# A graph network on sorted edges: groups of 17 tiles for 16, a setup in another order, and the Q table ahead of the P table

### Which function is being tuned?

```python
def hgnn_layer(x, W, b, src, dst, w):
    h = hyp_linear(x, W, b)
    msg = logmap0(h)[src] * w[:, None]
    agg = segment_sum(msg, dst, num_segments=n_nodes)
    return hyp_act(proj(expmap0(agg)))

def _L1_gnn_ref(x, edge_index, W1, b1, W2, b2):
    edge_features = concatenate([x[src], x[dst]], axis=-1)
    h = relu(edge_features @ W1 + b1)
    edge_out = h @ W2 + b2
    agg = segment_sum(edge_out, dst, num_segments=n)
    return agg / clip(counts, 1.0)[:, None]

h = maximum(_layernorm(x), 0.0)
x = x + _L0_gnn_ref(h, ...)        # two hgnn_layers
h = maximum(_layernorm(x), 0.0)
x = x + _L1_gnn_ref(h, ...)
```

### What does the change do?

48 groups of 2176 edges, the setup reordered, Q before P.

A group has 17 tiles. The ranks are kept in rows of 18, so that the one-hot by rank has an even innermost size; its last column is padding. Slots (128 a bucket), buckets (25) and windows (72 nodes) stay the same, and so do the blocks of the adjacency and the matmuls of the last pass per group. Padding edges now have sources spread over all nodes. In the setup GpSimd and ScalarE compute the source buckets and fields of the edge table, and VectorE does the layer norm before what is left of it. In the last pass Q is computed ahead of P and stored by quads of blocks, and the one-hots of the first group are built ahead of both.

```diff
-GT = 16
+GT = 17
+GTP = GT + GT % 2
-OWN = 2048.0
+OWN = 4096.0
...
-        S1 = [carve(GT * NS // 2, bf16).rearrange("p (s t) -> p s t", t=GT) for _ in range(2)]
+        S1 = [carve(GTP * NS // 2, bf16).rearrange("p (s t) -> p s t", t=GTP) for _ in range(2)]
...
+            pool.wait_ge(src_cast, 1)
+            pool.tensor_scalar(u[1], u[0], -float(NB // 2), 1.0 / NB, ALU.add, ALU.mult).then_inc(src_step, 1)
+            pool.wait_ge(src_step, 1)
+            pool.tensor_scalar(u[1], u[1], WHOLE, None, ALU.add).then_inc(src_step, 1)
+            pool.wait_ge(src_step, 2)
+            pool.tensor_scalar(u[1], u[1], WHOLE, None, ALU.subtract).then_inc(src_step, 1)
+            pool.wait_ge(src_step, 3)
+            pool.tensor_scalar(u[2], u[1], float(NB), None, ALU.mult).then_inc(src_step, 1)
+            pool.wait_ge(src_step, 4)
+            pool.tensor_tensor(u[0], u[0], u[2], ALU.subtract).then_inc(src_set, 1)
...
+            sc.wait_ge(src_in, 16)
+            nc.scalar.activation(u[0], srcI, ACT.Copy).then_inc(src_cast, 1)
+            sc.wait_ge(dst_in, 16)
+            nc.scalar.activation(dstT[:, :], dstI, ACT.Copy).then_inc(dst_set, 1)
+            sc.wait_ge(w_in, 16)
+            nc.scalar.activation(fieldT[:, :, 2, :], twice(wT[:, :]), ACT.Copy).then_inc(w_first, 1)
...
+            sc.wait_ge(src_set, 1)
+            nc.scalar.activation(fieldT[:, :, 0, :], twice(u[1]), ACT.Copy).then_inc(fields_set, 1)
+            sc.wait_ge(off_set, 1)
+            nc.scalar.activation(fieldT[:, :, 1, :], twice(offT[:, :]), ACT.Copy, bias=1.0).then_inc(fields_set, 1)
...
-            link(ve.tensor_copy(u[0], srcI))
-            ts(ui, u[0], 1.0 / NB, ALU.mult)
...
-            ts(bktT, twice(u[0]), -1.0, ALU.add)
-
+            ve.wait_ge(x_in, 32)
+            layer_norm(A[:, :, :], x_sb[:, :, :])
+            ve.sem_inc(norm_in, 1)
+            ask_square()
+
+            ve.wait_ge(w_first, 1)
+            ve.tensor_tensor(u[3], wT[:, :], fieldT[:, :, 2, 0], ALU.subtract).then_inc(rest_set, 1)
+            ve.wait_ge(src_set, 1)
+            link(ve.tensor_copy(bktT, twice(u[0])))
...
                 nc.vector.tensor_tensor(S1[k], slot_of,
-                                        rankT[:, bass.ds(g * GT, GT)].unsqueeze(1).broadcast_to([128, NS, GT]),
+                                        rankT[:, bass.ds(g * GTP, GTP)].unsqueeze(1).broadcast_to([128, NS, GTP]),
                                         ALU.is_equal).then_inc(slot1_set, 1)
...
             with sp.If(fast == 1):
-                sp.wait_ge(q3_set, len(QUADS))
...
-                    sp.dma_start(d, s).then_inc(q_stored, 16)
-                sp.wait_ge(q_stored, 32)
+                for c, bs in enumerate(QUADS):
+                    sp.wait_ge(q3_set, c + 1)
+                    b = slice(bs[0], bs[-1] + 1)
...
+                        sp.dma_start(d, s).then_inc(q_stored, 16)
+                sp.wait_ge(q_stored, 32 * len(QUADS))
...
             for c, bs in enumerate(QUADS):
                 pe.wait_ge(ht_quad, len(QUADS) + c + 1)
                 for i, b in enumerate(bs):
+                    last = mm(pq_ps[c][:, i, :], HT[:, b, :], W1b[:, :], start=True, stop=True)
+                last.then_inc(q_ps, 1)
+            for c, bs in enumerate(QUADS):
+                pe.wait_ge(q_read, c + 1)
+                for i, b in enumerate(bs):
                     last = mm(pq_ps[c][:, i, :], HT[0:F, b, :], W1a[:, :], start=True, stop=True)
                 last.then_inc(p_ps, 1)
...
-        ("x", inputs["x"]), ("src", tiles(inputs["src"], 0)), ("dst", tiles(inputs["dst"], -1)),
+        ("x", inputs["x"]), ("src", tiles(inputs["src"], np.arange(TILES * TE - E) % N)), ("dst", tiles(inputs["dst"], -1)),
```

More of the change, by code:

```diff
@@ L25 @@
 DB = EB // 2
-TURNS, TAIL = divmod(NG, 2)
+TURNS = (NG - 1) // 2
 CHUNKS = [range(b, min(b + CB, NB)) for b in range(0, NB, CB)]
@@ L36 @@
 EIGHTS = [range(b, min(b + 8, NB)) for b in range(0, NB, 8)]
-OWN = 2048.0
+OWN = 4096.0
+WHOLE = 12582912.0
 assert OWN >= GE
@@ L154, in gnn_kernel @@
         bktT = carve(TILES, bf16).rearrange("p (t d) -> p t d", d=2)
-        rankT = carve(TILES // 2, bf16)
-        slot_of = carve(NS * GT // 2, bf16).rearrange("p (s t) -> p s t", t=GT)
+        rankT = carve((NG + AHEAD) * GTP // 2, bf16)
+        slot_of = carve(NS * GTP // 2, bf16).rearrange("p (s t) -> p s t", t=GTP)
         minus = carve(64, bf16)[0:1, :]
@@ L172, in gnn_kernel @@
         end = at[0]
+        RQ = carve(NB * HID, parts=PN).rearrange("p (b h) -> p b h", h=HID)
+        OT0 = [carve(NB * NS // 2, parts=HR) for _ in range(2)]
         OTd = [[v.bitcast(bf16).rearrange("p (b s) -> p b s", s=NS) for v in pair] for pair in (
-            (A[0:HR, :, :].rearrange("p b f -> p (b f)"), aggTw[0:HR, 0:NB * NS // 2]),
+            OT0,
             (HTw[0:HR, 0:NB * NS // 2], HTw[0:HR, NB * NS // 2:NB * NS]))]
@@ L184, in gnn_kernel @@
         RP = QF
-        G = GP[0][:, 0:GT // 2, :].rearrange("p t (a f) -> p (t a) f", a=2)
+        G = GP[0][:, 0:GTP // 2, :].rearrange("p t (a f) -> p (t a) f", a=2)[:, 0:GT, :]
         M = H0.rearrange("p t h -> p (t h)")[:, 0:GT * (F + 1)].rearrange("p (t f) -> p t f", t=GT)
@@ L216, in gnn_kernel @@
         sums_ps = [PS[0:PN, o:o + NB * F].rearrange("p (b f) -> p b f", b=NB) for o in (2048, 2048 - F)]
-        edges_in, x_in, weights_in = sem("edges_in"), sem("x_in"), sem("weights_in")
+        x_in, dst_in, src_in, w_in, weights_in = (sem(n) for n in ("x_in", "dst_in", "src_in", "w_in", "weights_in"))
+        dst_set, src_cast, src_step, src_set = (sem(n) for n in ("dst_set", "src_cast", "src_step", "src_set"))
+        off_set, w_first, rest_set, w_second, fields_set = (sem(n) for n in (
+            "off_set", "w_first", "rest_set", "w_second", "fields_set"))
+        flag_set = sem("flag_set")
         consts_set = sem("consts_set")
@@ L235, in gnn_kernel @@
         self_ps, self_set = sem("self_ps"), sem("self_set")
+        squares_read = sem("squares_read")
         fin_ps, fin_set, out_stored = sem("fin_ps"), sem("fin_set"), sem("out_stored")
@@ L289, in groups @@
                 body(2 * j + 2, 0, j + 1)
+            if NG % 2 == 0:
+                body(NG - 1, 1, PAIRS)
         def turns(eng, body):
@@ L299, in turns @@
                 body(2 * j + 1, 1)
-            if TAIL:
-                body(NG - 1, 0)
+            for g in range(2 * TURNS, NG):
+                body(g, g % 2)
         def is_last(g):
@@ L330, in _, with by_sixteens @@
         def _(sp):
-            sp.dma_start(x_sb[:, :, :], x.rearrange("(p b) f -> p b f", b=NB)).then_inc(x_in, 16)
-            for t, d in ((dstI, dst_t), (srcI, src_t), (wT[:, :], w_t)):
-                sp.dma_start(t, d[:, :]).then_inc(edges_in, 16)
+            def by_sixteens(dest, source):
+                return [(dest[ps], source[ps]) for ps in (slice(0, 112), slice(112, PN))]
+            for d, s in by_sixteens(x_sb, x.rearrange("(p b) f -> p b f", b=NB)):
+                sp.dma_start(d, s).then_inc(x_in, 16)
+            sp.dma_start(srcI, src_t[:, :]).then_inc(src_in, 16)
+            sp.dma_start(dstI, dst_t[:, :]).then_inc(dst_in, 16)
+            sp.dma_start(wT[:, :], w_t[:, :]).then_inc(w_in, 16)
             sp.dma_start(yb[:, 0, :], b0.partition_broadcast(128)).then_inc(weights_in, 16)
@@ L390, in _, with load_sources @@
                         second_groups(sp, load_blocks)
-            def by_sixteens(dest, source):
-                return [(dest[ps], source[ps]) for ps in (slice(0, 112), slice(112, PN))]
-            def load_rows(g):
+            def load_sources(g):
                 row = slot_d[bass.ds(g, 1), :].rearrange("g s -> (g s)")
@@ L398, in load_rows, with load_destinations @@
                 sp.dma_start(src_bc, row[0:NB * NS].partition_broadcast(128)).then_inc(bc_in, 16)
+            def load_destinations(g):
+                row = slot_d[bass.ds(g, 1), :].rearrange("g s -> (g s)")
                 sp.wait_ge(s_spread_set, nth(g - 1))
                 sp.dma_start(dst_bc, row[EB * NS:(EB + NB) * NS].partition_broadcast(112)).then_inc(bc_in, 16)
-            sp.wait_ge(norm_in, 3)
             with sp.If(fast == 1):
-                load_rows(0)
+                sp.wait_ge(squares_read, 1)
+                load_sources(0)
+                sp.wait_ge(norm_in, 2)
+                load_destinations(0)
             with sp.If(fast == 0):
@@ L428, in load_next @@
                 if not is_last(g):
-                    load_rows(g + 1)
+                    load_sources(g + 1)
+                    load_destinations(g + 1)
                     load_window(g + 1, 1 - k)
             with sp.If(fast == 1):
-                sp.wait_ge(q3_set, len(QUADS))
-                for d, s in by_sixteens(q_d[0:N, :].rearrange("(p b) f -> p (b f)", b=NB),
-                                        Q3.rearrange("p b c f -> p (b c f)")):
-                    sp.dma_start(d, s).then_inc(q_stored, 16)
```

(131 more changed lines are left out.)

30 lines of the change are left out of this document (3 added, 27 removed).

### What does the profiler show before the change?

How to read it: one execution, slowest core, us unless ns; L and a number is a source line. 1 busy time by engine, 2 the same in 40 slices (tenths; PEclk the granted TensorE clock), 3 DMA queues, 4 the chain that set the end, 5 groups by cost and what they waited for, 6 DMA issues and landing times.

```text
span 1321.3 us, 56695 instructions
## 1 busy us (share of the span) xinstructions
PE 1126.4 (85%) x23735; PEld 1047.7 (79%) x23735; DVE 888.8 (67%) x1218; ACT 620.4 (47%) x1784; POOL 10.8 (1%) x20
## 2 busy tenths in 40 slices
PE   0228999988888888469997769999999999999998
PEld 0217877777777777368996569999999999999997
DVE  5879999999999998464555735554444554444552
ACT  0127888888888887300001633333333333333331
POOL 1000000000000000100000000000000000000000
PEclk9958999999999999779997779999999999999999
DMA  2002222222222222459980164444544444444440
GB/s 73 1 0 88 113 113 113 113 113 113 113 113 113 113 113 112 171 201 360 365 336 1 57 207 151 145 149 159 164 153 145 145 145 156 164 161 146 145 145 25
DMA packets 46842, 182.07 MB, mean 138 GB/s; under 512 B 20418, under 2 KB 20619, under 8 KB 46674
## 3 DMA queue, kind: packets, MB, share of 16 engines
q1 hardware_dynamic: 46798, 181.46, 38.3%
HBM read 130.49 MB, written 50.95 MB: 137 GB/s over the span
## 4 chain that ended last, share of the span: by engine, by line
PE 57%; DVE 26%; ACT 7%; issue 6%; DVEq 3%; DMA 2%; SPq 0%; ACTq 0%
PE PS L1370 17%; PE PS L1383 13%; PE PS L1372 11%; PE PS L1252 7%; DVE arena L915 5%; ACT arena L555 4%; DVE arena L878 3%; DVE arena L892 3%; DVE arena L900 3%; PE PS L1237 3%; PE PS L1280 2%; DVEq L322 1%; DVE arena L887 1%; DMA wT<-in_weight 1%; PE PS L1328 1%
## 5 line engine op out<-in xcount | busy, mean ns | idle before, releaser
L1370 PE MATMUL PS<-arena 125*128 125x128 bf16 x3825 | 366.9, 219 | 14.0 <-DMA arena<-q_table 13.5
L646 ACT ACTIVATE arena<-PS 128x512 f32<-128x512 f32 (+1 forms) x357 | 191.4, 551 | 347.0 <-PE PS L1372 347.0
L1370 PEld LDWEIGHTS PS<-arena 125*128 125x128 bf16 x3825 | 266.4, 97 | 18.2 <-issue 14.4
L1135 DVE TENSOR_TENSOR arena<-ramp,slot_dst 128x1800 f32<-128x1800 f32 x51 | 103.7, 2033 | 262.5 <-PE PS L1383 262.5
L1252 PE MATMUL PS<-arena,A 125*64 125x72 f32 x5100 | 189.8, 229 | 61.5 <-DVE aggTw L926 32.8
L1252 PEld LDWEIGHTS PS<-arena,A 125*64 125x64 f32 x5100 | 174.8, 138 | 71.9 <-DVE A L783 27.0
L555 ACT ACTIVATE arena<-arena 128x72 bf16<-128x72 bf16 x918 | 230.5, 343 | 1.5 <-DVE arena L900 1.5
L1372 PE MATMUL PS<-arena,HTw 108*128 108x128 bf16 x1250 | 173.0, 219 | 0.0
L1383 PE MATMUL PS<-arena 128*64 128x72 f32 x5100 | 170.6, 227 | 0.4 <-DVE RT L1146 0.4
L1383 PEld LDWEIGHTS PS<-arena 128*64 128x64 f32 x5100 | 163.1, 137 | 5.8 <-DVE RT L1146 0.6
L1372 PE MATMUL PS<-arena,A 108*128 108x128 bf16 x650 | 144.6, 222 | 0.0
(11 more groups left out here) (182 smaller groups left out, 1205.7 us busy)
## 6 DMA issues: line engine op xcount, KB each, us to landing
adjacency<-arena SPq DMA_DIRECT2D x51, 900.0 KB, 3.6
arena<-adjacency SPq DMA_DIRECT2D x51, 900.0 KB, 5.9
Bw<-slot_rows SPq DMA_DIRECT2D x51, 800.0 KB, 4.3
Cw<-slot_rows SPq DMA_DIRECT2D x51, 700.0 KB, 5.0
arena<-q_table SPq DMA_DIRECT2D x153, 18.0 KB
q_table<-arena SPq DMA_DIRECT2D x1, 2100.0 KB
slot_rows<-slot_row SPq DMA_DIRECT2D x52, 13.0 KB
x_sb<-in_x SPq DMA_DIRECT2D x1, 781.2 KB
```

Of the source, the lines that this page charges most:

```text
L646: nc.scalar.activation(Hs[k][:, bs[0]:bs[-1] + 1, :], ts_ps[(k + q) % 2][:, 0:len(bs), :], ACT.Relu)\
L1135: nc.vector.tensor_tensor(Os[k], ramp[:, 1:1 + W].unsqueeze(1).broadcast_to([128, NB, W]), slot_dst[:, bass.ds(g, 1), :].rearrange("p g b ...
L1370: mm(ps, OTs[k][:, b, :], P3[:, b, part, :], start=(part == 0), stop=False)
```

### How long did it take before?

| what | value |
|---|---|
| time, median of 3 | 1323.97 us |
| profiled execution, its own time | 1323.02 us |
| its span in the trace | 1321.3 us, 56,695 instructions |
| TensorE busy (matmul) | 1126.4 us, 85% |
| VectorE busy | 888.8 us, 67% |
| ScalarE busy | 620.4 us, 47% |
| GpSimd busy | 10.8 us, 1% |
| DMA | 182.07 MB, mean 138 GB/s |
| mean granted TensorE clock | 0.953 |
| chain that ended last | PE 57%, DVE 26%, ACT 7%, issue 6%, DVEq 3%, DMA 2% |

### What was expected?

The prediction took the kernel as a row of stages, each bound by one engine, with most time paid per group of edges. Terms of -31, -13, -5, -18 and -9 us summed to -76 us, 1248 us, range 1222 to 1272.

### What happened to the run time?

Change in run time: -6.5%.

The changed kernel takes 1237.78 us (median of 4; 1235.21 to 1240.23) against 1323.53 us (median of 4): a ratio of 0.935, 95% interval 0.9325 to 0.9374. That is 85.8 us less; the forecast was 76 less, 1248 us, with a range of 1222 to 1272.

A forecast was written before the change was run, and what follows sets the result against it.

The forecast's parts named there:

- The last pass: Final stage, TensorE busy throughout at 10.45 us a group, none sized by the tiles; three groups less: -31 us.
- The first layer: VectorE bounds, about 9.0 us a group, +0.3 us for a larger one; 48 x 9.3 against 51 x 9.0: -13 us.
- The second layer: 1,296 matmuls at 66 a group took 50 us, 2.5 us a group; one count matmul more is small: -5 us.
- Q ahead of P: Before the final stage: computing Q first, stored by quads, hides its 9.4 us store; last store and first load remain: -9 us.
- The setup: Layer norm goes first on VectorE, GpSimd and ScalarE build most edge tables, some table and flag work stays: -18 us.
- The order in the setup: On VectorE the layer norm, starting at 43.8 us behind the edge tables, now goes first; part of the -18 us.
- The feared side: Bucket over 128 slots or group over 72 nodes takes the any-order path, over 25,000 us; chance of slower 0.03.

### Why was the prediction right in the time and missed in one term?

**The main cause.** Most of the gain comes from three groups of edges fewer (48 of 17 tiles for 51 of 16): with groups of 16 tiles put back and all else left as changed, the kernel took 1286.3 us for 1237.8, so the groups are worth 48.5 of the 85.8 us. What that kernel still gains on the kernel before, 36.6 us, is the setup (27.3 us in the traces of the two kernels) and the stretch in which Q now goes ahead of P (8.0).

**The last pass, forecast -31 us: -32.2.** The forecast took TensorE as busy throughout, 10.45 us a group, and none of it sized by the tiles. That held: between 750 and 1200 us of the changed kernel TensorE is busy for all 450.0 us, its groups still follow each other every 10.46 us, the pass went from 549.5 to 517.4 us, and with 16 tiles back to 547.5.

**The first layer, forecast -13 us: -14.3 in the profile, -11 to -14 over four profiled kernels with the same group loop.** VectorE bounds it: from the first to the last group it is busy for 414.55 of 414.60 us before and for all 400.90 after. By the slices of the page of the kernel before, VectorE is at 90% or more from about 99 to 495 us, which is this layer; the 33 to 460 us given with that page, with the setup in them, are a misreading, as VectorE is busy for 65.5 of the setup's 88.7 us. The forecast set a period of 9.0 us a group and +0.3 us for a larger one; the period is 8.29 us and the growth 0.24 us (8.53). The 9.0 came out too long because the window that it was read from, 110 to 560 us, runs past the groups, the last of which has its one-hot of the sources at 516.0. Both errors are small and partly cancel: 51 x 8.29 - 48 x 8.53 = 13.4 us.

**The second layer, forecast -5 us: -6.4.** TensorE spends 129.08 / 51 = 2.53 us a group there, and a larger group costs one count matmul more: 122.70 / 48 = 2.56 us. The DMA is nearly as busy in this stage, with a share of 0.98 between 590 and 640 us before, and its loads are as large for either group (900 KB), so a stage bound by it would have gained much the same. TensorE is what bounds here: it is busy for 125.7 of 129.1 us before and for 120.5 of 122.7 after. In four further kernels with 17 tiles the stage took 123.8 to 124.6 us, and with 16 tiles put back 131.8, so the 6.4 carries a scatter of 2 to 3 us.

**Q ahead of P, forecast -9 us: -8.0, by another way than forecast in part.** The forecast said that computing Q ahead of P and storing it by quads hides the store of 9.4 us, and that the last quad's store and the first window's load remain on the path. The store is gone from the chain. But with Q stored at once, still ahead of P, the kernel took 1238.5 us for 1237.8: the quads bring nothing. And what remains is ScalarE: its P parts and a 5.0 us relu end at 715.5 us, while the first window's load had been issued at 705.7. The forecast didn't weigh ScalarE there, so that the size came out near is partly luck. No run puts P ahead of Q again; that the order is the cause is read from the chains of the two kernels.

**The setup, forecast -18 us: -27.3. This step failed in its size.** It moved the layer norm ahead of the edge tables on VectorE and took VectorE's start as 15.9 us, when the edge weights landed in the trace of before; an earlier start had no price in it. The layer norm started at 7.7 us. Its start so moved by 36.1 us (43.8 to 7.7) where a start at 15.9 gives 27.9, and the way from it to the first bucket one-hot grew by 8.8 us (44.9 to 53.7), near the 10 by which 27.9 becomes the forecast's 18.

The change also splits the load of x, 125 partitions, into 112 and 13, which the forecast didn't weigh. With x loaded in one piece again the layer norm starts at 12.2 us for 7.7, the first bucket one-hot comes at 68.2 us for 61.4, and the kernel takes 1244.8 us, 7.0 more. Without the split the setup would have gained 88.7 - 68.2 = 20.5 us, near the 18; so the split is 6.8 of the 9.3 us that were missed, and the rest fits the layer norm's start at 12.2 us, once x is there, for the 15.9 of the forecast. The edge weights, too, land at 10.1 us with the split and at 15.4 without. The Trainium skill, page DMA: Bandwidth & Descriptors, section Why a DMA increments its semaphore by 16 and not by 1, states that a transfer is spread over the largest number of engines up to 16 that divides its slowest dimension, which gives, as an estimate, 5 for 125 partitions and 16 for 112. The trace agrees in direction: in the window from 4 to 8 us the DMA moved 288 GB/s with the split and 234 without.

**The order in the setup** is a cause, as the forecast had it. With the layer norm put behind the edge tables, and the tables still on GpSimd and ScalarE, the kernel took 1257.8 us, 20 more. VectorE then stands idle until 20.6 us, but for one operation of 1.7 us, for GpSimd's source buckets, and the transposes and ScalarE's field copies, which had run beside VectorE, come into the chain. Moving the work and splitting the load, without the order, thus gained 88.7 - 79.5 = 9 us of setup. What the order would gain with the tables left on VectorE, no run shows.

**The feared side** was that a bucket overflows or a group spans too many nodes, which would take the general path at over 25,000 us by the forecast's estimate; the time shows that this path was not taken. Another way to a slower time, which the forecast didn't name, is that an odd size costs VectorE its rate; it doesn't: ranks in rows of 17 took 1.35 us for 1.34 in rows of 18, and the kernel 1239.2 us.

### What carries over to other kernels?

When work is paid per group and most of its instructions don't depend on the group's size, read the fixed cost of a group in each stage from that stage's bounding engine, and grow the group while its data fits; here three groups of 51 gave 48.5 us (no run tried more than 17 tiles). In a setup, look first at when the inputs land and which engine stands idle until then: the split of one load was worth 7.0 of the 85.8 us. A store taken off the path is hidden as soon as anything else ends later; read what ends last then before making it finer.

### What did the runs show of the hardware that had not been expected?

Some of VectorE's operations take longer beside GpSimd's new work. In the changed kernel's timeline (start us, us, engine line), GpSimd:

```profile
4.70 2.70 POOL L492 MEMSET HTw<- 1x3125 f32 x1
...
9.87 4.03 POOL L500 TENSOR_SCALAR arena<-arena 128x850 f32<-128x850 f32 x1
...
18.86 2.00 POOL L506 TENSOR_TENSOR arena<-arena 128x850 f32<-128x850 f32 x1
```

and VectorE beside it (in brackets the idle time before, and what ended it):

```profile
4.68 2.74 DVE L758 TENSOR_SCALAR halfp<-halfp 128x1 f32<-128x1 f32 x2
...
19.23 3.18 DVE L872 TENSOR_TENSOR arena<-wT,arena 128x850 f32<-128x850 f32 x1 [0.25 <-DVE A L786]
```

The first line holds two operations; the second of them, on two elements a partition, takes 2.55 us, where the operations of its line on one element take 0.15, and ends at 7.42 us, when GpSimd's memset ends (7.40). The subtraction of the weights (L872) takes 3.18 us, while with the layer norm behind the tables it took 1.67, and GpSimd's next operation beside it stretched from 2.35 to 3.4 us instead. The Trainium skill, page SBUF — State Buffer, section Who interferes with whom, states that the two engines share a pair of ports, that VectorE contends for it in its modes with two ports, or with two inputs in SBUF beside a GpSimd operation that reads SBUF, and that whichever issues first holds it for its whole instruction while the other is blocked. The two stretches above agree with that. A third doesn't, and there the measurement decides: with x loaded in one piece the same subtraction began 0.4 us into a GpSimd operation and took 2.09 us, where a wait for that operation's end would have made it 3.6 (GpSimd's times in a trace are rough).

```profile
23.27 2.36 POOL L503 TENSOR_SCALAR arena<-arena 128x850 f32<-128x850 f32 x1
23.66 2.09 DVE L871 TENSOR_TENSOR arena<-wT,arena 128x850 f32<-128x850 f32 x1 [0.25 <-DVE A L785]
```

On VectorE the first two stretches are 2.4 and 1.5 us, in a setup of 61.4; what they cost the kernel no run shows.

An odd innermost size doesn't halve the rate, but is not free either: 2176 elements in rows of 17 took 1.350 us and 2304 in rows of 18 took 1.342. In the kernel with 16 tiles put back the same operation has 2048, in rows of 16:

```profile
L940 DVE TENSOR_TENSOR arena<-arena 128x2048 bf16<-128x2048 bf16 x51 | 62.4, 1223 | 0.0
```

Between 1.223 and 1.342 us lies 1.28 for 2176 elements, as an estimate from these two; the odd rows took 0.07 us more, and why is open. The Trainium skill, page Vector Engine (DVE) Microarchitecture Reference, section Performance modes, states that with two sources a pair of elements may span two rows of odd length. That the time stayed near 1.3 us agrees with it.
